# Second layer of a graph-network and expert kernel: transposes of normalized rows and of own rows change places in the hand-written order

## The chip, the cores and the metric

One core of a Trainium2 chip runs the kernel. Times are device microseconds (us) of that core, from its runs; the profile is one further execution with the hardware profiler on.

## What is computed

The input is x (6250 rows of 512), 100,000 edges (src, dst sorted by dst), and the weights. First two graph layers (GNN), then a mixture of 8 experts of which each row uses two:

```python
def _sage_layer(h, src, dst, W_self, W_neigh, b, n_nodes):
    agg = segment_sum(h[src], dst, num_segments=n_nodes)
    deg = segment_sum(ones_like(dst), dst, num_segments=n_nodes)
    h_neigh = agg / maximum(deg, 1.0)[:, None]
    return relu(h @ W_self + h_neigh @ W_neigh + b)

x = x + _L0_gnn_ref(_layernorm(x), src, dst, ...)      # two _sage_layer calls
x = x + _L0_ffn_ref(_layernorm(x)[None], ...)[0]       # Wg logits, top 2 of 8, experts
```

## The kernel before, in words

All engines run from one hand-written order. The rows of the graph are cut into 49 tiles of 128 (here called groups or tiles, `g`). A tile's edges lie in a window of 17 blocks of 128 edges (`ST = 17`), some 16 of them new. For each block GpSimd gathers 128 rows of 2 KB from DRAM into a ring of 28 slots (`SLOTS`, L732, `store_all<-h_scratch,srcT` in the second layer, `store_all<-xn_scratch,srcT` in the first). VectorE writes a 0/1 selection matrix per block (L1344), and TensorE multiplies it with the gathered rows (L1800 high half, L1801 low half; in the first layer also L1798 for the degree) and so sums a tile's neighbours in PSUM. L1807 closes a tile and raises the semaphore `node`.

SyncE passes on what the ring needs: for each landed block it raises `arr` (L615), and once per four blocks it waits until TensorE has used up the oldest ones (L624, semaphore `seg`, which each L1801 raises) and raises `slot` (L625), on which GpSimd waits before every fourth gather. A gather thus starts only when the block that had its slot has been multiplied and SyncE has seen it.

The other work of a tile is hung into this stream. `layer()` walks over the 17 places of a tile, `for k in range(ST + 1)`, and at place k first issues the functions of `hooks[k]`, each for the tile `d` back, and then the sums of block k. Every engine has its own table of hooks. The functions that matter here, in the second layer (`l == 1`):

- own rows: `load_self` (ScalarE queue, L899) loads the 128 own rows; `self_t_t` (TensorE, L1816) transposes them into the PSUM bank `sT_p`; `self_hi` (ScalarE, L950) and `self_lo` (VectorE, L1367) split them into `sT`; `dense(0..3)` (TensorE, L1836 for the bias, L1770 `wts,sT`) multiply them.
- neighbours: `evac` (ScalarE, L943, waits for `node`), `agg_t` (TensorE, L1824), `agg_hi` (L955), `agg_lo` (L1373), `dense(4..7)` (L1770 `wts,aT`) in the tile after.
- `residual`, `stats`, `moments` (VectorE, L1387, L1392, L1396), `sqrt2` (ScalarE, L971), `scale`, `offset` (VectorE, L1400, L1404) and `norm2` (ScalarE, L978) make the normalized rows two tiles back.
- `xT_t` (TensorE, L1852) transposes the normalized rows of three tiles back into `xT_p`, which is the same PSUM bank as `sT_p`; `xT_copy` (ScalarE, L984) empties it; `logits` (TensorE, L1861) multiplies by Wg; VectorE finds the two experts (L1409 to L1453); `prefix` (TensorE, L1875), `places` and others (VectorE, L1443 on) and `place_ids` (TensorE, L1882) number the rows.

Because the bank is shared, `self_t_t` waits for `xTc` (L984 of an earlier tile) and `xT_t` waits for `selfLo` (L1367):

```python
sT_p = xT_p
# self_t_t
if l == 1 and not (isinstance(n, int) and n < 3):
    pe.wait_ge(S["xTc"], n - 2)
# xT_t
pe.wait_ge(S["selfLo"], min(n + 3, NT) if isinstance(n, int) else n + 3)
```

In the kernel before, own rows are transposed at place 1, the normalized rows at place 5. After the last tile `drain()` finishes the work of the last tiles in an order of its own. The expert stage, which fills the time from about 2576 us on, has no hooks.

Of the kernel before, what the change touches and what calls it, by code (L numbers as in the profile page):

```python
# [40 lines left out]
KC = D // P  # L41
NT = -(-N // P)
# [50 lines left out]
def build(nc, x, src, dst, w_self1, w_neigh1, b1, w_self2, w_neigh2, b2, Wg, W1, eb1, W2, eb2, gamma, beta, out):  # L93
# [6 lines left out]
    with ExitStack() as ctx:  # L100
# [731 lines left out]
        def _(act):  # L832
# [43 lines left out]
            for l in range(2):  # L876
                S = L[l]
# [108 lines left out]
                def drain(z):  # L986
                    p = z % 2
                    evac(z, p)
                    self_hi(z, p)
                    xT_copy(z - 2, p)  # L990
                    agg_hi(z, p)
                    load_x(z, p)
                    sqrt2(z - 1, 1 - p)
                    store_res(z - 1, 1 - p)
                    norm2(z - 1, 1 - p)
                    store_norm(z - 1, 1 - p)
                    xT_copy(z - 1, 1 - p)
                    sqrt2(z, p)
                    norm2(z, p)
                    store_norm(z, p)  # L1000
                    xT_copy(z, p)
                    store_res(z, p)

                hooks = {1: [(evac, 1)], 3: [(self_hi, 1)], 4: [(load_self, 0)], 9: [(agg_hi, 1)]}
                if l == 0:
                    hooks.update({8: [(relu, 2)], 12: [(store_res, 2)]})
                else:
                    hooks.update({8: [(xT_copy, 3)], 10: [(store_res, 2), (load_x, 1)], 11: [(sqrt2, 2)], 14: [(norm2, 2)],
                                  16: [(store_norm, 2)]})
                layer(act, l, hooks, early={0: [load_raw], 13: [expert_hi], 17: [store_split]} if l == 0 else None,  # L1010
                      drain=drain if l else None)
# [75 lines left out]
        def _(dve):  # L1087
# [215 lines left out]
            for l in range(2):  # L1303
                S = L[l]
# [220 lines left out]
                    assert kg[0] == GATED - 1  # L1525
                    dve.sem_inc(s_gate, 1)

                hooks = {0: [(next_iota, 0)], 4: [(self_lo, 1)], 11: [(agg_lo, 1)]}
                if l == 0:
                    hooks.update({0: [(degree, 1), (over_degree, 1), (next_iota, 0)], 10: [(low_half, 2)]})  # L1530
                else:
                    hooks[4].insert(0, (one_hot(1), 4))
                    hooks[11] += [(scale, 2), (offset, 2)]
                    hooks.update({1: [(places, 4), (positions, 4), (whole, 4)], 2: [(row_of, 4), (row_float, 4), (column, 4)],
                                  3: [(one_hot(0), 4)], 5: [(spares, 4)], 8: [(residual, 2)], 9: [(stats, 2)],
                                  10: [(moments, 2)], 12: [(logits, 3), (largest, 3)], 13: [(experts, 3), (numbers, 3)],
                                  14: [(masks, 3), (others, 3)]})

                def listing(n, p):
                    for f in (whole, row_of, row_float, column, one_hot(0), one_hot(1)):  # L1540
# [196 lines left out]
        def _(pe):  # L1737
# [41 lines left out]
            for l in range(2):  # L1779
# [29 lines left out]
                def self_t_t(n, p):  # L1809
                    pe.wait_ge(S["self"], n * 16 + 16)  # L1810
                    pe.wait_ge(S["selfLo"], n)
                    if l == 1 and not (isinstance(n, int) and n < 3):
                        pe.wait_ge(S["xTc"], n - 2)
                    for k in range(KC):
                        for h in range(2):
                            i = pe.matmul(sT_p[:, k * P:(k + 1) * P], self_t[:, h * D + k * P:h * D + (k + 1) * P],  # L1816
                                          down[l][:], start=h == 0, stop=h == 1)
                    i.then_inc(S["selfT"], 1)
# [28 lines left out]
                def xT_t(n, p):  # L1847
                    pe.wait_ge(S["xn2"], n + 1)
                    pe.wait_ge(S["xTc"], n)
                    pe.wait_ge(S["selfLo"], min(n + 3, NT) if isinstance(n, int) else n + 3)  # L1850
                    for k in range(KC):
                        i = pe.transpose(xT_p[:, k * P:(k + 1) * P], xn2_t[:, k * P:(k + 1) * P], ident[:])  # L1852
                    i.then_inc(S["xT"], 1)
# [37 lines left out]
                if l == 1:  # L1891
# [1 line left out]
                    pe.wait_ge(L[0]["rdeg0"], NT)  # L1893
                    pe.wait_ge(s_b1P, 2)
                    pe.wait_ge(s_bound, SCALED)
                hooks = {1: [(self_t_t, 1)], 7: [(agg_t, 1)]}
                hooks.update({2 * k: [(dense(KC + k), 2)] for k in range(KC)})
                hooks.update({9 + 2 * k: [(dense(k), 1)] for k in range(KC)})
                if l == 1:
                    hooks.update({5: [(xT_t, 3)], 8: [(place_ids, 4)], 17: [(prefix, 3)]})  # L1900
                    hooks[11].append((logits, 3))

                def drain(z):
                    p = z % 2
                    self_t_t(z, p)
                    for k in range(KC, 2 * KC):
                        dense(k)(z - 1, 1 - p)
                    agg_t(z, p)
                    place_ids(z - 3, 1 - p)
                    xT_t(z - 2, p)  # L1910
                    for k in range(KC):
                        dense(k)(z, p)
                    logits(z - 2, p)
                    for k in range(KC, 2 * KC):
                        dense(k)(z, p)
                    prefix(z - 2, p)
# [92 lines left out]
```

## Time and profile before

| | us |
|---|---|
| median of 3 runs | 3277.72 (3276.55 to 3278.86) |
| the profiled execution | 3297.89 |
| its span, first to last instruction | 3296.1 |
| first layer, first to last gather | 122.9 to 1294.4 |
| second layer, first to last gather | 1330.1 to 2515.1 |
| granted TensorE clock, mean | 0.894 of full speed |

TensorE is busy for 79% of the span, GpSimd 61%, VectorE 42%, ScalarE 25%; the transfers keep the 16 DMA engines busy at a mean rate of 201 GB/s. Two kinds of waits stand out on TensorE and GpSimd inside the layers: "PE ps L1852 <- DVE sT L1367", and "POOL store_all L732 <- SPq L625". A time in brackets behind an instruction is how long its engine sat idle before it, and the name behind the arrow what ended that; "issue" means that the profile shows no releaser, "remote" that the signal came from nothing it could name.

### The profile page before, as it was taken

To read this page: it belongs to the slowest core of one execution; us is meant where nothing else is said; L and a number is where in the kernel's file an instruction comes from. 1 tells how busy PE (TensorE), PEld (TensorE's weight loads), DVE (VectorE), ACT (ScalarE), POOL (GpSimd) and SP (SyncE) were. 2 spreads that over 40 slices of the span, in tenths; PEclk is the share of its full clock that TensorE was granted. 3 is DMA by queue.
4 is the path that set the end of the run, shared out by engine and by line. 5 is a ranking of instruction groups with operands and counts; after the bars stand their busy time and mean duration, and the time that the engine had idled before them with its cause. 6 is when DMAs were issued, how large, how long until landed. Compare 5 with 4: busy or idle time off the path is not lost.

```text
span 3296.1 us, 57381 instructions
## 1 busy us (share of the span) xinstructions
PE 2592.6 (79%) x12092; PEld 1614.5 (49%) x12093; DVE 1397.6 (42%) x3740; ACT 839.6 (25%) x1611; POOL 2004.7 (61%) x2229
## 2 busy tenths in 40 slices
PE   0178878778887788478878778777788799999997
PEld 0034444444443344245444444444445577777775
DVE  8513222222222222134344444343344666766665
ACT  6301111111111111011111111111111455555554
POOL 0366666666666664566666666666663466666665
PEclk9978888888888898778888988888899899999998
DMA  7567888878887665677777777677775566656643
GB/s 278 191 200 252 256 270 261 264 252 272 257 260 219 195 199 155 221 212 213 219 214 223 212 213 220 206 211 221 213 221 169 137 158 141 129 105 134 135 78 64
DMA packets 239301, 663.45 MB, mean 201 GB/s; under 512 B 47224, under 2 KB 48818, under 8 KB 236168
## 3 DMA queue, kind: packets, MB, share of 16 engines
q0 software_dynamic: 151472, 464.79, 51.4%
q10 hardware_dynamic: 62388, 128.09, 11.3%
q1 hardware_dynamic: 25380, 69.89, 6.6%
q8 instruction: 21, 0.34, 0.0%
q14 instruction: 40, 0.33, 0.0%
HBM read 550.93 MB, written 111.69 MB: 201 GB/s over the span
## 4 chain that ended last, share of the span: by engine, by line
PE 59%; issue 17%; another core or an unknown queue 9%; DVE 6%; ACT 3%; DVEq 2%; DMA 1%; ACTq 1%; SPq 0%; POOL 0%; POOLq 0%
PE ps L1770 31%; PE ps L1800 10%; PE ps L1801 9%; PE ps L1824 1%; PE ps L1934 1%; PE ps L1946 1%; PE ps L1816 1%; PE ps L1852 1%; ACT store_all L861 1%; PE ps L1836 1%; DMA wts<-expert_weights_scratch 1%; PE ps L1861 1%; DVE sT L1367 1%; DVEq L393 1%
## 5 line engine op out<-in xcount | busy, mean ns | idle before, releaser
L732 POOL DMA_INDIRECT store_all<-xn_scratch,srcT x782 | 779.7, 997 | 511.3 <-issue 213.7
L732 POOL DMA_INDIRECT store_all<-h_scratch,srcT x782 | 755.8, 967 | 464.6 <-SPq L625 215.5
L1800 PE MATMUL ps<-store_all,sel 128*128 x1680 | 700.0, 417 | 95.9 <-issue 76.5
L1801 PE MATMUL ps<-store_all,sel 128*128 x1680 | 702.0, 418 | 56.3 <-issue 54.7
L1770 PE MATMUL ps<-wts,aT 128*128 128x512 f32 x1176 | 470.9, 507 | 87.0 <-issue 84.3
L1770 PE MATMUL ps<-wts,sT 128*128 128x512 f32 x1176 | 414.6, 460 | 20.1 <-issue 19.7
L1344 DVE TENSOR_TENSOR sel<-iota_g,dstT 128x384 f16<-128x384 f32 (+2 forms) x602 | 306.0, 527 | 157.9 <-remote 60.1
L943 ACT ACTIVATE of_experts<-ps,rdeg 128x512 f32<-128x512 f32 x98 | 67.4, 687 | 1115.4 <-remote 762.1
L1770 PEld LDWEIGHTS ps<-wts,aT 128*128 128x128 f32 x1176 | 249.6, 220 | 194.8 <-issue 142.7
L1800 PEld LDWEIGHTS ps<-store_all,sel 128*128 128x128 f16 x1680 | 179.8, 107 | 298.2 <-issue 236.1
L1770 PE MATMUL ps<-wts,m_hT 128*128 (+1 forms) x1224 | 313.3, 404 | 5.4 <-DVE m_hT L1646 4.5
L1770 PE MATMUL ps<-wts,m_xT 128*128 (+1 forms) x1224 | 311.2, 403 | 4.5 <-DVE m_xT L1589 3.5
L1770 PEld LDWEIGHTS ps<-wts,sT 128*128 128x128 f32 x1176 | 220.6, 195 | 117.8 <-issue 59.6
L1770 PEld LDWEIGHTS ps<-wts,m_hT 128*128 128x128 f32 x1224 | 222.7, 188 | 74.9 <-issue 28.2
L1770 PEld LDWEIGHTS ps<-wts,m_xT 128*128 128x128 f32 x1224 | 223.2, 189 | 51.7 <-issue 5.5
L1801 PEld LDWEIGHTS ps<-store_all,sel 128*128 128x128 f16 x1680 | 169.5, 101 | 124.4 <-issue 92.5
L1798 PE MATMUL ps<-up_col,sel 128*128 128x2 f16 x840 | 149.6, 178 | 87.1 <-DVE sel L1344 52.1
L778 POOL DMA_INDIRECT out<-store_all,idx_s x102 | 165.4, 1622 | 86.4 <-issue 73.0
L1798 PEld LDWEIGHTS ps<-up_col,sel 128*128 128x128 f16 x840 | 88.6, 105 | 255.1 <-issue 222.7
L1354 DVE TENSOR_SCALAR deg_m<-ps 128x1 f32<-128x1 f32 x49 | 7.7, 158 | 461.6 <-remote 405.7
L761 POOL DMA_INDIRECT store_all<-xn_scratch,idx_x x105 | 106.0, 1009 | 123.4 <-PE ps L1934 103.4
L1031 ACT ACTIVATE store_all<-ps,b1T 128x128 f32<-128x128 f32 x408 | 116.4, 368 | 234.4 <-issue 167.2
(296 smaller groups left out, 3162.1 us busy)
## 6 DMA issues: line engine op xcount, KB each, us to landing
expert_weights_scratch<-w_both ACTq DMA_DIRECT2D x64, 512.0 KB
wts<-expert_weights_scratch SPq DMA_DIRECT2D x64, 512.0 KB
store_all<-in_L_ffn_W ACTq DMA_DIRECT2D x64, 256.0 KB
of_experts<-xn_scratch ACTq DMA_DIRECT2D x49, 256.0 KB
of_experts<-h_scratch ACTq DMA_DIRECT2D x49, 256.0 KB
store_all<-in_x ACTq DMA_DIRECT2D x49, 256.0 KB
store_all<-xn_scratch,srcT POOLq DMA_INDIRECT x782
store_all<-h_scratch,srcT POOLq DMA_INDIRECT x782
```

The source lines that it names most:

```text
L393: return eng.value_load(cell, min_val=0, max_val=top)
L732: pool.indirect_dma_start(rows[:, t % SLOTS, :], None, rows_d, bass.IndirectOffsetOnAxis(ap=srcT[:, t:t + 1], axis=0)).then_inc(s_rows[t % ...
L761: pool.indirect_dma_start(m_x2[:, half], None, xn2_d, bass.IndirectOffsetOnAxis(ap=idx_x[:, half:half + 1], axis=0)) \
L778: pool.indirect_dma_start(out, bass.IndirectOffsetOnAxis(ap=idx_s[:, half:half + 1], axis=0), m_y2[:, half], None, compute_op=ALU.add).the ...
L861: i = act.activation(to, xj, ACT.Identity, bias=ln_b[c % 2][pn, j:j + 1], scale=ln_r[c % 2][pn, j:j + 1])
L943: act.activation(agg_s[:], agg_p[p], ACT.Identity, scale=by[:, g:g + 1] if isinstance(g, int) else by[:, bass.ds(g, 1)]).then_inc(S["evac" ...
L1031: i = act.activation(m_hr[:, k, :], mhT_p[:, k * P:(k + 1) * P], ACT.Relu, bias=bias)
L1344: dve.tensor_tensor(sel[:, s:s + w, :], iota_g[:, p, :].unsqueeze(1).to_broadcast([P, w, P]), dstT[:, bass.ds(t, w)].unsqueeze(2).to_broad ...
L1770: i = pe.matmul(out_ap, lhs[:, a, k, :], w[:, b, k, :], start=start and k == chunks[0] and (a, b) == (0, 0), stop=stop and k == chunks[-1] ...
L1798: pe.matmul(deg_p[p], sel[:, s, :], up_col[:], start=k == 0, stop=False)
L1800: pe.matmul(agg_p[p], sel[:, s, :], row[:, 0:D], start=k == 0, stop=False)
L1801: pe.matmul(agg_p[p], sel[:, s, :], row[:, D:2 * D], start=False, stop=False) \
```

## The change

The tables of hooks are changed, in both layers where they share a table, and the two waits on the shared PSUM bank are swapped to match. TensorE: in the second layer `xT_t` goes from place 5 to 1, `logits` from 11 to 7, `place_ids` from 8 to 9; in both layers `self_t_t` from 1 to 5, `agg_t` from 7 to 8, `dense(0..3)` from 9, 11, 13, 15 to 10, 12, 14, 16. ScalarE and VectorE follow: `xT_copy` 8 to 4, `self_hi` 3 to 7, `load_self` 4 to 8, `agg_hi` 9 to 10, `self_lo` 4 to 8, `agg_lo` 11 to 12, with `scale` and `offset` behind it, the expert choice a place earlier. No instruction is added or removed in a tile.

```diff
# ScalarE
-                hooks = {1: [(evac, 1)], 3: [(self_hi, 1)], 4: [(load_self, 0)], 9: [(agg_hi, 1)]}
+                hooks = {1: [(evac, 1)], 7: [(self_hi, 1)], 8: [(load_self, 0)], 10: [(agg_hi, 1)]}
                 if l == 0:
-                    hooks.update({8: [(relu, 2)], 12: [(store_res, 2)]})
+                    hooks.update({9: [(relu, 2)], 12: [(store_res, 2)]})
                 else:
-                    hooks.update({8: [(xT_copy, 3)], 10: [(store_res, 2), (load_x, 1)], 11: [(sqrt2, 2)], 14: [(norm2, 2)],
+                    hooks[10] += [(store_res, 2), (load_x, 1)]
+                    hooks.update({4: [(xT_copy, 3)], 11: [(sqrt2, 2)], 14: [(norm2, 2)],
                                   16: [(store_norm, 2)]})
# VectorE
-                hooks = {0: [(next_iota, 0)], 4: [(self_lo, 1)], 11: [(agg_lo, 1)]}
+                hooks = {0: [(next_iota, 0)], 8: [(self_lo, 1)], 12: [(agg_lo, 1)]}
...
-                    hooks[4].insert(0, (one_hot(1), 4))
-                    hooks[11] += [(scale, 2), (offset, 2)]
+                    hooks[8].append((residual, 2))
+                    hooks[12] += [(scale, 2), (offset, 2), (experts, 3), (numbers, 3)]
...
# TensorE
-                    if l == 1 and not (isinstance(n, int) and n < 3):
-                        pe.wait_ge(S["xTc"], n - 2)
+                    if l == 1 and not (isinstance(n, int) and n < 2):
+                        pe.wait_ge(S["xTc"], n - 1)
...
-                    pe.wait_ge(S["selfLo"], min(n + 3, NT) if isinstance(n, int) else n + 3)
+                    pe.wait_ge(S["selfLo"], min(n + 2, NT) if isinstance(n, int) else n + 2)
...
-                hooks = {1: [(self_t_t, 1)], 7: [(agg_t, 1)]}
+                hooks = {5: [(self_t_t, 1)], 8: [(agg_t, 1)]}
                 hooks.update({2 * k: [(dense(KC + k), 2)] for k in range(KC)})
-                hooks.update({9 + 2 * k: [(dense(k), 1)] for k in range(KC)})
+                hooks.update({10 + 2 * k: [(dense(k), 1)] for k in range(KC)})
                 if l == 1:
-                    hooks.update({5: [(xT_t, 3)], 8: [(place_ids, 4)], 17: [(prefix, 3)]})
-                    hooks[11].append((logits, 3))
+                    hooks.update({1: [(xT_t, 3)], 7: [(logits, 3)], 9: [(place_ids, 4)], 17: [(prefix, 3)]})
```

`drain()` of ScalarE and TensorE is put into the same order: `xT_t` and `xT_copy` of the third tile from the end come first, before the own rows of the last tile.

TensorE, one tile of the second layer's loop, before (L1816 own rows' transposes, L1852 normalized rows', L1770 products, L1824 neighbours' transposes, L1861 logits; the rows L1800 and L1801 of the 17 blocks lie between):

```order
L1816 MATMUL ps<-down,of_experts 128x128 x8
...
L1770 MATMUL ps<-wts,aT 128x512 x3
...
L1852 MATMUL ps<-ident,store_all 128x128 x4
...
L1824 MATMUL ps<-ident,of_experts 128x128 x4
...
L1882 MATMUL ps<-w_both,oh_r 128x400
...
L1836 MATMUL ps<-bias,one 128x512
L1770 MATMUL ps<-wts,sT 128x512 x3
...
L1861 MATMUL ps<-wg_s,store_all 128x8 x4
```

The same tile with the change:

```order
L1852 MATMUL ps<-ident,store_all 128x128 x4
...
L1770 MATMUL ps<-wts,aT 128x512 x3
...
L1816 MATMUL ps<-down,of_experts 128x128 x8
...
L1861 MATMUL ps<-wg_s,store_all 128x8 x4
...
L1824 MATMUL ps<-ident,of_experts 128x128 x4
...
L1882 MATMUL ps<-w_both,oh_r 128x400
...
L1836 MATMUL ps<-bias,one 128x512
L1770 MATMUL ps<-wts,sT 128x512 x3
```

L1852 and L1816 have changed places, and the logits stand four places earlier.

ScalarE, the same tile, before (L943 evacuates the neighbours' sums, L950 is the own rows' copy, L899 the load of the next own rows, L984 the copy of the transposed normalized rows):

```order
L943 ACTIVATE of_experts<-ps,rdeg 128x512
L950 ACTIVATE sT<-ps 128x512
...
L899 DMA of_experts<-h_scratch 128x1024
...
L984 ACTIVATE store_all<-ps 128x512
L955 ACTIVATE aT<-ps 128x512
```

and with the change:

```order
L943 ACTIVATE of_experts<-ps,rdeg 128x512
...
L984 ACTIVATE store_all<-ps 128x512
L950 ACTIVATE sT<-ps 128x512
...
L899 DMA of_experts<-h_scratch 128x1024
L955 ACTIVATE aT<-ps 128x512
```

L984 now stands directly behind L943; what TensorE waits for before the second use of the bank is L984 alone, where it was L950 on ScalarE and then L1367 on VectorE.

## Rows read from the trace of the kernel before

**Rows 1.** The page: its first line, and the second layer's gathers
```profile
span 3296.1 us, 57381 instructions
...
L732 POOL DMA_INDIRECT store_all<-h_scratch,srcT x782 | 755.8, 967 | 464.6 <-SPq L625 215.5
```

**Rows 2.** Waits of TensorE, second layer, 1500.1 to 2479.8 (us, times, longest)
```profile
PE ps L1852 <- DVE sT L1367: 135.4, 33, 5.9
```

**Rows 3.** Busy time by stretch: two of 40 tiles, two of one tile
```profile
core 0: us, PE busy (x) PEld busy (x) DVE busy (x) ACT busy (x) POOL busy (x), PEclk, DMA share, GB/s
288.20:1253.00 964.80, 770.10 (x3619) 403.72 (x3618) 255.06 (x517) 155.16 (x230) 639.51 (x642) 0.85 0.78 245
1500.10:2479.80 979.70, 766.46 (x3534) 459.44 (x3533) 401.39 (x1366) 143.09 (x240) 619.40 (x644) 0.89 0.73 215
1299.80:1315.20 15.40, 15.40 (x91) 8.74 (x91) 2.48 (x6) 3.04 (x5) 0.00 (x0) 1.00 0.12 35
2522.20:2538.80 16.60, 16.60 (x89) 10.43 (x88) 6.75 (x27) 3.60 (x6) 0.00 (x0) 1.00 0.21 64
```

**Rows 4.** Line 1807, which closes a tile, in each layer's stretch of 40 tiles
```profile
L1807 PE MATMUL ps<-zero_row,zero x41: 160/245/245, 288.0 to 1252.7; 2*128 2x2 f32 x41
...
L1807 PE MATMUL ps<-zero_row,zero x41: 265/266/369, 1500.1 to 2479.7; 2*128 2x2 f32 x41
```

**Rows 5.** Timeline of the second layer, 1905 to 1924 us (start, us)
```profile
1905.91 0.82 ACT L978 ACTIVATE store_all<-x_t,nmr,rstd 128x512 f32<-128x512 f32 x1 [0.43 <-issue]
...
1913.11 0.27 PE L1807 MATMUL ps<-zero_row,zero 2*128 2x2 f32 x1
...
1914.56 0.61 PE L1816 MATMUL ps<-down,of_experts 128*128 128x128 bf16 x8
...
1916.72 0.56 DVE L1344 TENSOR_TENSOR sel<-iota_g,dstT 128x384 f16<-128x384 f32 x1 [2.36 <-PE ps L1801]
...
1917.94 0.38 PE L1801 MATMUL ps<-store_all,sel 128*128 x1
...
1919.56 0.69 ACT L943 ACTIVATE of_experts<-ps,rdeg 128x512 f32<-128x512 f32 x1 [12.83 <-remote]
...
1921.13 0.60 ACT L950 ACTIVATE sT<-ps 128x512 fp32r<-128x512 f32 x1 [0.88 <-remote]
...
1921.76 0.69 DVE L1367 TENSOR_TENSOR sT<-ps,sT 128x512 fp32r<-128x512 f32 x1 [0.44 <-ACT sT L950]
...
1922.60 1.08 PE L1852 MATMUL ps<-ident,store_all 128*128 128x128 f32 x4 [4.27 <-DVE sT L1367]
...
1923.48 0.63 PE L1800 MATMUL ps<-store_all,sel 128*128 x1
```

**Rows 6.** Timeline of GpSimd in the second layer
```profile
1909.42 0.94 POOL L732 DMA_INDIRECT store_all<-h_scratch,srcT  x1 [2.09 <-SPq L625]
1910.66 0.95 POOL L732 DMA_INDIRECT store_all<-h_scratch,srcT  x1 [0.30 <-issue]
...
1918.40 0.94 POOL L732 DMA_INDIRECT store_all<-h_scratch,srcT  x1 [0.30 <-issue]
1921.63 0.94 POOL L732 DMA_INDIRECT store_all<-h_scratch,srcT  x1 [2.29 <-SPq L625]
...
1933.82 0.94 POOL L732 DMA_INDIRECT store_all<-h_scratch,srcT  x1 [2.01 <-SPq L625]
```

**Rows 7.** Timeline of GpSimd in the first layer
```profile
758.54 0.94 POOL L732 DMA_INDIRECT store_all<-xn_scratch,srcT  x1 [2.04 <-SPq L625]
...
770.51 0.95 POOL L732 DMA_INDIRECT store_all<-xn_scratch,srcT  x1 [1.69 <-SPq L625]
...
782.55 0.94 POOL L732 DMA_INDIRECT store_all<-xn_scratch,srcT  x1 [2.13 <-SPq L625]
```

**Rows 8.** Longest wait of TensorE, first layer, 288.2 to 1253 us
```profile
PE ps L1770 <- issue: 66.9, 100, 3.5
```

**Rows 9.** Timeline of TensorE in the first layer
```profile
753.74 0.38 PE L1800 MATMUL ps<-store_all,sel 128*128 x1 [1.29 <-issue]
```

**Rows 10.** Wait of GpSimd for a free slot, second layer, 1500.1 to 2479.8 us
```profile
POOL store_all L732 <- SPq L625: 186.7, 82, 3.9
```

**Rows 11.** The same wait in the first layer, 288.2 to 1253 us
```profile
POOL store_all L732 <- SPq L625: 150.6, 73, 3.2
```

More of the change, by code:

```diff
@@ L988, in drain @@
                     evac(z, p)
+                    xT_copy(z - 2, p)
                     self_hi(z, p)
-                    xT_copy(z - 2, p)
                     agg_hi(z, p)
@@ L1531, in _ @@
                 else:
-                    hooks[4].insert(0, (one_hot(1), 4))
-                    hooks[11] += [(scale, 2), (offset, 2)]
+                    hooks[8].append((residual, 2))
+                    hooks[12] += [(scale, 2), (offset, 2), (experts, 3), (numbers, 3)]
                     hooks.update({1: [(places, 4), (positions, 4), (whole, 4)], 2: [(row_of, 4), (row_float, 4), (column, 4)],
-                                  3: [(one_hot(0), 4)], 5: [(spares, 4)], 8: [(residual, 2)], 9: [(stats, 2)],
-                                  10: [(moments, 2)], 12: [(logits, 3), (largest, 3)], 13: [(experts, 3), (numbers, 3)],
-                                  14: [(masks, 3), (others, 3)]})
+                                  3: [(one_hot(0), 4)], 4: [(one_hot(1), 4)], 5: [(spares, 4)], 9: [(stats, 2)],
+                                  10: [(moments, 2)], 11: [(logits, 3), (largest, 3)], 13: [(masks, 3), (others, 3)]})
                 def listing(n, p):
@@ L1895, in _ @@
                     pe.wait_ge(s_bound, SCALED)
-                hooks = {1: [(self_t_t, 1)], 7: [(agg_t, 1)]}
+                hooks = {5: [(self_t_t, 1)], 8: [(agg_t, 1)]}
                 hooks.update({2 * k: [(dense(KC + k), 2)] for k in range(KC)})
-                hooks.update({9 + 2 * k: [(dense(k), 1)] for k in range(KC)})
+                hooks.update({10 + 2 * k: [(dense(k), 1)] for k in range(KC)})
                 if l == 1:
-                    hooks.update({5: [(xT_t, 3)], 8: [(place_ids, 4)], 17: [(prefix, 3)]})
-                    hooks[11].append((logits, 3))
+                    hooks.update({1: [(xT_t, 3)], 7: [(logits, 3)], 9: [(place_ids, 4)], 17: [(prefix, 3)]})
                 def drain(z):
                     p = z % 2
-                    self_t_t(z, p)
+                    xT_t(z - 2, p)
                     for k in range(KC, 2 * KC):
                         dense(k)(z - 1, 1 - p)
+                    self_t_t(z, p)
                     agg_t(z, p)
+                    logits(z - 2, p)
                     place_ids(z - 3, 1 - p)
-                    xT_t(z - 2, p)
                     for k in range(KC):
                         dense(k)(z, p)
-                    logits(z - 2, p)
                     for k in range(KC, 2 * KC):
```

## The prediction

> **What bounds the kernel now.** I read the page first, then the waits of TensorE, then busy time by stretch, and last the timeline of one tile. The page gives the second layer's 782 gathers 755.8 us of work and 464.6 us of idle time before them, of which 215.5 us end with SyncE's L625, the signal that slots of the ring are free [rows 1]. So GpSimd doesn't set the pace by its own work: it waits for slots, and slots are freed by what TensorE has multiplied. TensorE's largest wait in the second layer is the one that the change is about: L1852, the transposes of the normalized rows, stood 33 times for L1367, the own rows' low half, in 40 tiles, 135.4 us together, 4.1 us each [rows 2]. At first sight this is worth 4% of the kernel.
>
> Three readings speak against it.
>
> First, the two layers keep one pace. From the closing of one tile to the closing of the fortieth after it, L1807 needs 1252.7 - 288.0 = 964.7 us in the first layer and 2479.7 - 1500.1 = 979.6 us in the second [rows 4]: 24.1 and 24.5 us a tile. But the first layer has no L1852 and no such wait. In its place TensorE there loses time with no releaser named: 66.9 us before L1770 alone in 40 tiles [rows 8], or 1.29 us before an L1800 in the middle of a tile [rows 9]. TensorE is busy for 770 of 965 us and for 766 of 980 us [rows 3]: the same idle share, once without and once with the wait that goes. The last tile of each layer, for which no gather runs any more (GpSimd 0.00), takes 15.4 and 16.6 us, all of it TensorE's work [rows 3]. So it isn't the work of a tile that makes 24 us, and in a tile without gathers neither is the chain over L1367.
>
> Second, GpSimd starts eight gathers 1.25 us apart (1909.42, 1910.66, ...) and then waits 2.0 to 2.3 us: the bursts begin at 1909.42, 1921.63 and 1933.82, 12.2 us apart [rows 6], and in the first layer at 758.54, 770.51 and 782.55, 12.0 us apart [rows 7]. Two bursts of eight are the 16 new blocks of a tile: 24 us, in both layers, whatever TensorE does between.
>
> Third, TensorE's signals arrive late, and they arrive when GpSimd pauses. L1807 closes the tile at 1913.11 + 0.27, but ScalarE's L943, which waits for just that, starts at 1919.56, 6.2 us later; VectorE's L1344 waits for the last L1801 of the tile until 1916.72; the own rows are transposed by 1914.56 + 0.61, and their copy L950 starts only at 1921.13 [rows 5]. The last gather of the burst starts at 1918.40 and ends at 1919.34; L943, L950 and the next burst (1921.63) all follow within 2.3 us [rows 5, 6]. I read this as a cycle: a burst holds back TensorE's signals, the missing signals stop SyncE and so GpSimd, the pause lets the signals through, and the next burst starts. The wait before L1852 is then a symptom. The copies cost 0.60 + 0.69 us; the other 5 us of the path from L1816 to L1852 are the signal that is held back. The Trainium skill, "Perfetto Trace Analysis", section "Tensor Engine Instruction (MATMUL, LD_WEIGHTS)", says that the end of a matmul in a profile is estimated and that the signal leaves only after PSUM has acknowledged the writes; it would allow TensorE to be still at work in part of the idle 4.27 us, which lowers what can be won.
>
> **The change part by part.** The sum is made against the profiled execution, 3297.9 us (span 3296.1, 1.8 us around it); it lies 20.2 us above the median of the runs, 3277.7, and I take differences over unchanged.
>
> 1. L1852 at place 1, L1816 at place 5 (second layer). The same eight plus four matmuls, so no work is added. What stands between the two uses of the bank is now L984 (0.60 us, the same size as L950) in place of L950 and L1367. By the timeline: L943 at 1919.56 as before, since it waits for L1807; L984 at about 1921.13, ended by 1921.73; L1816 at about 1921.9 where L1852 started at 1922.60. The wait shrinks from 4.3 to about 3.6 us and goes to L1816. That is 0.7 x 33 = 23 us of TensorE's idle time, if nothing else sets the pace; 0 if the burst cycle does.
> 2. What that is worth under the cycle: the second layer's tile is 24.5 - 24.1 = 0.4 us longer than the first's, GpSimd's waits for slots are 186.7 us against 150.6 [rows 10, 11]. The most that a better order can bring, if it makes the second layer as quick as the first, is 0.4 x 49 = 18 us. The least is a sixth of it (0.7 of 4.3 us of the wait go), 3 us. I take 5, near the lower end, because most of the wait stays by step 1.
> 3. Logits at place 7, expert choice a place earlier: VectorE's short operations run beside TensorE; only a slack grows, 0 us. Bounds 0 and -2 us, by L1875's short waits.
> 4. Own rows' products at 10 to 16, `self_hi`, `self_lo`, `load_self` four places on, in both layers. The chain from L1816 to the first product has 5 places where it had 8; TensorE needs 24.1 / 17 = 1.4 us for a place, and the copies 0.60 + 0.69. The load on ScalarE's queue keeps its 14 places. Covered, 0 us; if the cover goes it is the third rival.
> 5. `agg_t`, `agg_hi`, `agg_lo` one place on, in both layers: their consumer stands at place 0 of the next tile, 0 us. `norm2` and its chain wait behind `residual`, now behind `self_lo`; L978 starts at 1905.91 and TensorE closes the tile at 1913.11 [rows 5], so a microsecond or two more are covered; its reader L1852 has come four places nearer.
> 6. Drain: once, some 37 us long, the chain of the last tile unchanged; 0 to -2 us, taken as 0.
>
> Sum: -5 us: 3293 profiled, **3273 us** as a median. Bounds of this case: -18 with a few us of noise in the tiles with an extra block, and +6: 3260 to 3284.
>
> **The rivals.**
>
> *TensorE sets the pace after all.* For it: SyncE does wait for TensorE's L1801, and 135 us are idle. Were TensorE 4 us ahead in every tile, SyncE could free a third batch of slots before the signals stop, and a burst had 12 gathers: 12 x 1.25 + 2.2 = 17.2 us, 1.43 us a gather against 12.2 / 8 = 1.53. Over 782 gathers 72 us: **3206**. Its ends are the 23 us of step 1, 3254, and the full 135.4, 3142. Against it: the first layer, which has no such wait, has bursts of eight too. 22%.
>
> *The clock comes back as well.* After the wait an L1800 takes 0.63 us where the L1801 before it took 0.38 [rows 5], that is 1.2 and not 2.4 GHz; the mean granted clock of the layer is 0.89 [rows 3]. Without the wait, TensorE would stay at the high level and win more than the wait itself; then GpSimd's own pace is the floor: 782 x 1.25 = 978 us where the gathers now take 2515.1 - 1330.1 = 1185, so 207 us less, **3070**. Against it: the first layer, without this wait, has the lower clock, 0.85 [rows 3]. 4%. The Trainium skill, "TensorE: Matmul & The Clock Gate", section "HAM oscillation — how this bites in real kernels", has this rule, that recurring idle gaps throttle TensorE anew each time and cost more than their own length; by it the change would be worth more than its waits.
>
> *The normalized rows come too late (slower).* L1852 is now wanted at place 1 instead of 5, directly after the tile's closing. If the second burst of a tile holds back L1824's signal, L955 waits for it on ScalarE, and behind it in the queue stand L971 and L978: they would start with the next pause, some 6 us late as L943 does, against a slack of 1913.11 - 1906.73 = 6.4 us before the tile closes. The path decides from 6.4 us of delay on; a little beyond it costs TensorE 1 us a tile, 43 us over the tiles that have the step: **3321**, between 3285 and 3360. The same would show as a wait of L1770 `wts,sT` for L1367. For it: held signals cost 6.2 us in one place already. Against: a tile needs these rows once, and the pause comes before its end. 16%.
>
> *The change doesn't do what it says.* The full wait moves from L1852 to L1816: it is in the main case, at its upper end.
>
> **How the numbers follow.** The main case has 58%. A difference of 0.2%, 6.6 us, is about what a measurement of this kernel can tell from none; of the main case 17 points lie beyond it on the fast side (a gain nearer 18 than 3 us), 39 within, 2 beyond it on the slow side. Faster 0.17 + 0.22 + 0.04 = 0.43, same 0.39, slower 0.02 + 0.16 = 0.18. The range 3195 to 3302 leaves out the clock rival (4), a quarter of the first rival (6) and half of the third (8), together 18%.
>
> **What would show it.** Right: "L1852 <- L1367" gone, in its place a wait of L1816 for L984 or time without a releaser of 100 us and more; bursts of eight gathers about 12 us apart in the second layer; tiles of 24.1 to 24.5 us; L943 still some 6 us behind L1807. Wrong: bursts of 12 or more, or tiles under 23.5 us (TensorE set the pace); L1852 waiting for L978, or L1770 for L1367, by 1 us and more a tile (the slower rival); a granted clock of 0.95 in the layer (the clock). If the layer gets shorter by over 18 us while the bursts stay at eight, my reading of the cycle has failed.

## The result and the profile after

The changed kernel takes 3272.15 us (median of 12 runs, 3266.38 to 3282.36), the kernel before took 3278.96 beside it (12 runs, 3274.54 to 3284.32). The ratio is 0.9979, 95% interval 0.9970 to 0.9988: 6.8 us less. A second comparison (experiment e11 below) gave 0.9985, 0.9974 to 0.9996. In the medians that is 4.4 us less. So the change is a small gain, some 4 to 7 us, against 135 us of waits that it was aimed at.

The profiled execution of the changed kernel took 3273.04 us, its span 3271.3. That is 25 us less than the one of before and not 6.8: the execution profiled before lay 20 us above the median that stood beside it. Differences between these two traces are therefore read as shares and as kinds of wait, and lengths are compared within one comparison, further down.

The page of the changed kernel, its first line and the second layer's gathers, as [rows 1]:

```profile
span 3271.3 us, 57381 instructions
...
L732 POOL DMA_INDIRECT store_all<-h_scratch,srcT x782 | 761.4, 974 | 437.1 <-issue 212.5
```

TensorE's waits in some 40 tiles of the second layer (1490 to 2460 us; total, times, longest), as [rows 2]:

```profile
PE ps L1770 <- issue: 38.2, 28, 4.2
PE ps L1824 <- issue: 22.7, 37, 1.6
PE ps L1800 <- issue: 21.5, 30, 1.9
PE ps L1816 <- ACT store_all L984: 20.6, 13, 5.4
PE ps L1801 <- issue: 18.1, 26, 1.7
PE ps L1816 <- issue: 11.0, 6, 2.8
...
PE ps L1875 <- DVE out_s L1454: 4.0, 3, 1.6
```

The row of 135.4 us is gone. 15% of it (20.6 us) is the same wait for the bank in its new place, L1816 for L984. Most of the rest has no releaser named, and stands at L1770, L1824, L1800 and L1801. At three of these the first layer had it all along: before the change 66.9 us at L1770, 41.8 at L1800 and 34.2 at L1801, but 0.8 at L1824.

Busy time by stretch, the last tile of the second layer, then 40 tiles of the second layer and 40 of the first, as [rows 3]; and the line that closes a tile in the same 40 tiles of the second, as [rows 4]:

```profile
core 0: us, PE busy (x) PEld busy (x) DVE busy (x) ACT busy (x) POOL busy (x), PEclk, DMA share, GB/s
2492.50:2509.10 16.60, 16.60 (x89) 10.31 (x89) 6.64 (x27) 3.60 (x6) 0.00 (x0) 1.00 0.21 64
...
1486.90:2440.90 954.00, 795.13 (x3533) 456.51 (x3533) 385.46 (x1365) 142.98 (x240) 623.25 (x640) 0.87 0.72 220
291.70:1243.80 952.10, 749.18 (x3619) 401.20 (x3618) 256.65 (x517) 155.16 (x230) 632.88 (x641) 0.85 0.79 248
```

```profile
L1807 PE MATMUL ps<-zero_row,zero x41: 159/266/266, 1486.7 to 2440.7; 2*128 2x2 f32 x41
```

Here one can do the account of the 135.4 us. Before, the 40 tiles held 766.5 us of TensorE's work and 979.7 - 766.5 = 213.2 us of idle time. Now it is 795.1 of work and 158.9 idle. Of the wait that went, 213.2 - 158.9 = 54.4 us are gone as idle time, and the other 81.0 are idle elsewhere. Of those 54.4, 28.7 came back as busy time: 3533 matmuls now fill 0.225 us each, 3534 filled 0.217. The smaller part of that is slower matmuls. Taken one by one, with their overlaps, they last 0.395 us on average after 0.391, 1% more, at a granted clock of 0.87 after 0.89. The rest is that fewer of them overlap: the profile's busy time counts overlapping matmuls once, and each gap between two of them ends an overlap (3323 pairs overlap, 3396 did). What is left is 25.7 us of length, 0.64 us a tile, and a good part of that is the long execution profiled before. Both layers now take the same 23.8 us a tile.

GpSimd's waits for a free slot in the second layer, same stretch, as [rows 10]:

```profile
POOL store_all L732 <- issue: 176.0, 571, 1.2
POOL store_all L732 <- SPq L625: 159.8, 79, 2.8
```

The wait for slots is 159.8 us in 79 pauses where it was 186.7 in 82. Counted from the timeline over the whole layer, 70 of 89 bursts still have eight gathers and 12 have twelve; before it was 81 and 4 of 97.

The ring has a second condition. SyncE frees the slots of four blocks only after it has passed on the landing of a block that comes `LAG` = 20 blocks later (`forward()`, L629), and the ring has 28 slots, so every group of four gathers also needs the landing of the gather eight before it. Bursts of eight could come from that alone. SyncE's own waits, same stretch, speak against it:

```profile
SPq L624 <- PE ps L1801: 259.2, 72, 7.4
SPq L624 <- remote: 147.7, 32, 7.4
SPq L615 <- DMA store_all<-h_scratch,srcT: 12.7, 11, 2.3
```

It stands 406.9 us at L624, for TensorE's signal that the blocks are used, and 12.7 us for landings. In 69 of GpSimd's 76 pauses from 1500 to 2400 us SyncE had stood over 2 us at L624 just before it freed the slots.

One tile in the timeline of the changed kernel, 1911 to 1931 us, as [rows 5, 6] (start, duration, engine, line):

```profile
1911.93 0.16 PE L1807 MATMUL ps<-zero_row,zero 2*128 2x2 f32 x1 [0.81 <-issue]
1912.53 0.94 POOL L732 DMA_INDIRECT store_all<-h_scratch,srcT  x1 [1.93 <-SPq L625]
1912.80 0.69 ACT L943 ACTIVATE of_experts<-ps,rdeg 128x512 f32<-128x512 f32 x1 [4.49 <-DMA xn_scratch<-store_all]
...
1915.13 1.06 PE L1852 MATMUL ps<-ident,store_all 128*128 128x128 f32 x4
...
1919.76 0.60 ACT L984 ACTIVATE store_all<-ps 128x512 f32<-128x512 f32 x1 [6.27 <-remote]
...
1920.50 0.61 PE L1816 MATMUL ps<-down,of_experts 128*128 128x128 bf16 x8 [1.12 <-ACT store_all L984]
...
1926.69 0.95 POOL L732 DMA_INDIRECT store_all<-h_scratch,srcT  x1 [0.30 <-issue]
1929.60 0.18 PEld L1824 LDWEIGHTS ps<-ident,of_experts 128*128 128x128 f32 x1 [1.30 <-issue]
1929.80 0.60 ACT L950 ACTIVATE sT<-ps 128x512 fp32r<-128x512 f32 x1 [9.44 <-remote]
...
1930.23 0.94 POOL L732 DMA_INDIRECT store_all<-h_scratch,srcT  x1 [2.60 <-SPq L625]
```

This tile closes at the end of a pause of GpSimd, and its signal is quick: L943 starts 0.7 us behind L1807. The next signal falls into a burst of twelve gathers: L1852 ends at 1916.19, its copy L984 starts at 1919.76, 3.6 us late. The third falls there too: L1816 ends at 1921.11, and L950 starts at 1929.80, 8.7 us later and after the burst's last gather has ended (1927.64). So in this tile a signal arrives late in a burst, whichever transposes stand first. It is not so in every tile: over 42 tiles of the second layer L943 starts 2.0 us behind L1807 in the median, over 5 us in 4 of them (before the change 2.1 us, and 11).

### The profile page after: what moved, and what is told of

It is laid out like the page before. It is cut to its first block, busy times and chain, and to the rows that moved or that the text cites. A ratio compares the mean times of both kernels' runs of the same rounds, so it can differ in the third digit from the quotient of the medians.

```text
span 3271.3 us, 57381 instructions
## 1 busy us (share of the span) xinstructions
PE 2605.6 (80%) x12092; PEld 1613.9 (49%) x12093; DVE 1383.8 (42%) x3740; ACT 839.7 (26%) x1611; POOL 2004.4 (61%) x2229
## 4 chain that ended last, share of the span: by engine, by line
PE 53%; issue 17%; another core or an unknown queue 15%; DVE 5%; ACT 4%; ACTq 3%; DVEq 1%; POOL 1%; DMA 0%; SPq 0%; POOLq 0%
PE ps L1770 30%; PE ps L1800 7%; PE ps L1801 7%; PE ps L1933 1%; PE ps L1945 1%; PE ps L1816 1%; PE ps L1824 1%; DVE sel L1345 1%; ACT store_all L861 1%; PE ps L1861 1%; ACTq L941 1%; PE ps L1836 1%; DVEq L393 1%; ACTq L926 1%
## 5 line engine op out<-in xcount | busy, mean ns | idle before, releaser
L1800 PE MATMUL ps<-store_all,sel 128*128 x1680 | 708.9, 422 | 96.4 <-issue 74.5
L1801 PE MATMUL ps<-store_all,sel 128*128 x1680 | 708.0, 421 | 68.1 <-issue 66.6
L1770 PE MATMUL ps<-wts,sT 128*128 128x512 f32 x1176 | 453.2, 497 | 99.1 <-issue 59.6
L1770 PE MATMUL ps<-wts,aT 128*128 128x512 f32 x1176 | 445.7, 489 | 56.2 <-issue 55.3
L1800 PEld LDWEIGHTS ps<-store_all,sel 128*128 128x128 f16 x1680 | 182.6, 109 | 328.1 <-issue 277.1
L1770 PEld LDWEIGHTS ps<-wts,sT 128*128 128x128 f32 x1176 | 242.2, 214 | 205.6 <-issue 102.6
L1368 DVE TENSOR_TENSOR sT<-ps,sT 128x512 fp32r<-128x512 f32 x98 | 67.7, 691 | 604.0 <-issue 459.3
L1770 PE MATMUL ps<-wts,m_xT 128*128 (+1 forms) x1224 | 312.9, 404 | 6.9 <-DVE m_xT L1589 3.7
L1770 PE MATMUL ps<-wts,m_hT 128*128 (+1 forms) x1224 | 313.2, 404 | 5.8 <-DVE m_hT L1646 4.2
L1770 PEld LDWEIGHTS ps<-wts,aT 128*128 128x128 f32 x1176 | 236.9, 209 | 151.7 <-issue 95.2
L943 ACT ACTIVATE of_experts<-ps,rdeg 128x512 f32<-128x512 f32 x98 | 67.4, 687 | 883.2 <-remote 468.4
L1770 PEld LDWEIGHTS ps<-wts,m_hT 128*128 128x128 f32 x1224 | 222.6, 188 | 75.5 <-issue 28.8
L1770 PEld LDWEIGHTS ps<-wts,m_xT 128*128 128x128 f32 x1224 | 224.4, 190 | 54.6 <-issue 8.0
L1801 PEld LDWEIGHTS ps<-store_all,sel 128*128 128x128 f16 x1680 | 171.5, 102 | 113.3 <-issue 91.9
L950 ACT ACTIVATE sT<-ps 128x512 fp32r<-128x512 f32 x98 | 58.5, 597 | 614.2 <-remote 564.5
```

What stands on the lines that cost most here:

```text
L943: act.activation(agg_s[:], agg_p[p], ACT.Identity, scale=by[:, g:g + 1] if isinstance(g, int) else by[:, bass.ds(g, 1)]).then_inc(S["evac" ...
L1368: dve.tensor_tensor(sT[:, 1].rearrange("p k n -> p (k n)"), sT_p, sT[:, 0].rearrange("p k n -> p (k n)").bitcast(F32), ALU.subtract).then_ ...
L1770: i = pe.matmul(out_ap, lhs[:, a, k, :], w[:, b, k, :], start=start and k == chunks[0] and (a, b) == (0, 0), stop=stop and k == chunks[-1] ...
L1800: pe.matmul(agg_p[p], sel[:, s, :], row[:, 0:D], start=k == 0, stop=False)
L1801: pe.matmul(agg_p[p], sel[:, s, :], row[:, D:2 * D], start=False, stop=False) \
```

## The experiments

In each of four comparisons the kernels ran on one chip beside the kernel before; its median was 3305.6, 3294.3 (one run), 3280.4 and 3281.1 us. So times are compared only within one, and a kernel with a single run is known no better than the runs of one kernel scatter, some 8 us either way. "Layer" below is the time from a layer's first gather to its last, and "tile" the mean of 40 tiles between closings, as in [rows 4].

### First comparison: which part of the change acts

**e1**, the kernel before, profiled again.

> The kernel before, profiled once more beside the changed one, since its profiled execution was 20 us above the median of its runs. Burst cycle: layer 2's tile 24.0 to 24.2 us between line 1807's records (it was 24.5), layer 1's 23.9 to 24.1, gathers again in bursts of eight about 12 us apart, L1852 waiting for L1367 some 130 us. TensorE sets the pace: layer 2's tile stays at 24.5, so that the changed kernel's 23.85 in its profile is a gain of 0.6 us a tile.

3303.67 us beside a median of 3305.64. Layers 1167.9 and 1188.4 us, tile 24.02 and 24.46.

**e2**, the second layer changed alone:

```diff
-                hooks = {5: [(self_t_t, 1)], 8: [(agg_t, 1)]}
+                hooks = {5: [(self_t_t, 1)], 8: [(agg_t, 1)]} if l else {1: [(self_t_t, 1)], 7: [(agg_t, 1)]}
...
-                hooks.update({10 + 2 * k: [(dense(k), 1)] for k in range(KC)})
+                hooks.update({(10 if l else 9) + 2 * k: [(dense(k), 1)] for k in range(KC)})
```

and the tables of ScalarE and VectorE likewise.

> The new order in the second layer alone; the first layer has the order of before. If the gain of the change comes from the second layer (the removed wait): ratio 0.998 to 0.9965, as quick as the changed kernel or up to 5 us quicker, since the changed first layer showed a new wait of L1770 for L1368 (29.4 us in 40 tiles). If it comes from the first layer: ratio 1.000.

**e3** is the reverse, the first layer changed alone.

> The new order in the first layer alone, the second as before. If the second layer brings the gain: ratio 0.999 to 1.001. If the first layer's spacing of the products brings it: 0.998. If the new wait for L1368 costs what it shows: 1.001 or more.

e2 took 3292.85 us, ratio 0.9961 (0.9948 to 0.9975); e3 3307.64, ratio 1.0006 (0.9995 to 1.0017). The second layer makes the whole gain that can be measured: 1174.0 us in e2, under the 1188.4 and 1179.1 of the two kernels of this comparison that leave it in its old order (e1, e3). Their difference of 9 us is also how far one profile's layer can be trusted. The first layer gains nothing, and its profile has a new row. Here are TensorE's waits for the own rows' copies in 40 tiles of the first layer, first of e3 and then of the changed kernel; e1 and e2, with the old order there, have no such row:

```profile
PE ps L1772 <- DVE sT L1368: 48.0, 12, 7.0
```

```profile
PE ps L1770 <- DVE sT L1368: 29.4, 10, 6.9
```

That is the cover of the own rows' chain, which I had put at "Covered, 0 us": with five places between L1816 and the first product instead of eight, every fourth tile has a signal late enough to stop TensorE, for 3 to 4 us. It costs e3 no time that can be measured (its interval leaves room for 5.6 us): like the wait that was removed, the wait that was added hardly counts.

Busy time by stretch of e1 and then of e2, 900 us of the second layer each, shows the same account as above, now within one comparison:

```profile
1500.00:2400.00 900.00, 709.69 (x3234) 426.76 (x3233) 367.22 (x1243) 131.93 (x221) 570.78 (x589) 0.88 0.71 214
```

```profile
1500.00:2400.00 900.00, 751.82 (x3279) 430.08 (x3278) 354.82 (x1267) 132.39 (x223) 583.35 (x597) 0.86 0.71 217
```

At 24.46 and 24.14 us a tile this is 19.3 us busy and 5.2 idle in e1, 20.2 and 4.0 in e2: of 1.2 us of idle time saved in a tile, 0.9 came back as busy time. As above, little of that is slower matmuls (0.400 us each after 0.396, granted clock 0.86 after 0.88) and most of it fewer overlaps.

### Slower gathers

**e4** (first comparison): a small operation of GpSimd ahead of each gather of the second layer. It is built on the changed kernel, as e5 to e9 are.

```diff
+                        pool.memset(spare[:, t:t + 1], 0.0)
```

> The changed kernel with one tiny GpSimd memset ahead of each of the second layer's 782 gathers; call what it adds to the spacing of two gathers d (I guess 0.1 to 0.2 us). Burst cycle: a burst is eight times (1.25 + d) plus the pause of 2 us, so the second layer grows by nearly 782 d, 80 to 150 us, though GpSimd waits for slots for over 150 us there. TensorE sets the pace: GpSimd's waits shrink from 160 us by the same amount and the layer keeps its 1161 us from first to last gather within 20.

3309.05 us beside 3305.64 (one run). The dose failed: the gathers stand 1.254 us apart as before, so the small operation fits into the 0.30 us that lie between two gathers anyway. Still the second layer took 1186.9 us, 13 more than in e2, which has the same order there. One profile doesn't carry that difference, and the run doesn't decide the question.

**e5** (second comparison) makes it larger, 128x256 elements, and waits for the end of the one before:

```diff
+                        alone(pool, s_spare, t)
+                        pool.memset(spare[:], 0.0).then_inc(s_spare, 1)
```

> The changed kernel with a larger memset (128 x 256) ahead of each gather of the second layer, and a wait for the one before, since the tiny one fell into the 0.3 us between two gathers and cost nothing. It should add d = 0.2 to 0.4 us to the spacing of 1.25 us. Burst cycle: each burst of eight grows by 8 d, the layer from first to last gather by nearly 782 d, 150 to 300 us, and the pause of about 2 us stays. TensorE sets the pace: the pauses (160 us in the layer) take it up, 0 us at d = 0.2, 150 at d = 0.4.

3291.34 us beside 3294.27 (one run each). GpSimd's waits, 1500 to 2480 us, as [rows 10]:

```profile
POOL store_all L737 <- issue: 66.5, 371, 1.8
POOL store_all L737 <- POOL spare L736: 47.0, 267, 0.4
POOL spare L736 <- SPq L627: 27.9, 31, 1.3
POOL store_all L737 <- SPq L627: 7.3, 4, 1.9
```

The gathers are 1.443 us apart, 0.19 more, which is 148 us for 782 of them. The layer took 1187.6 us, against 1161 to 1180 in the changed kernel and the other experiments with the new order that put nothing before the gathers (e2, e6 to e11): 7 to 27 us longer. The rest was paid by the pauses. They fell from some 165 us in 90 to 42 us in 30, and most bursts grew to between 16 and 31 gathers. My cycle, a burst of eight plus a fixed pause, forecast the full 148 us; it fell here.

**e12** (fourth comparison, on e2) does the same in both layers with 128x128 elements.

```diff
+                    alone(pool, s_spare, l * TT + t)
+                    pool.memset(spare[:], 0.0).then_inc(s_spare, 1)
```

> The kernel of e2 with a memset of 128 x 128 and the wait for the one before ahead of each gather, in both layers: spacing about 1.33 us instead of 1.25. At 1.25 us a tile had 20.0 us of GpSimd's own and 3.9 of pauses, at 1.44 us (e5) 23.1 and 0.9, both near 24. If GpSimd's rate is what slows TensorE, and more than in proportion, a rate between is quicker: 21.3 us and 1 us of pauses, tile 22.3, ratio to before 0.94 to 0.96. If TensorE's progress under gathers is 24 us a tile at any rate: the pauses take up the difference (about 2.7 us a tile), tile 24.0 to 24.2, ratio 0.996 to 1.000 as e2. If each slows the other: 1.00 to 1.01.

3347.34 us, ratio 1.0212 (1.0198 to 1.0226). GpSimd's waits in its second layer, 1500 to 2480 us:

```profile
POOL spare L735 <- SPq L627: 95.9, 56, 2.3
POOL store_all L736 <- issue: 73.1, 442, 1.9
POOL store_all L736 <- POOL spare L735: 47.4, 186, 0.5
POOL store_all L736 <- SPq L627: 9.7, 5, 1.9
```

The gathers are 0.08 us further apart (1.333), 125 us over both layers. Against e2's 0.9961 the kernel lost 2.5%, 82 us: two thirds of it. In the two profiles each layer is 28 us longer than e2's, 56 together. The time is beyond all three cases of the expectation. Fewer bursts are of eight (24 of 72) and most of the others longer, but the pauses of 2 us stayed, 71 in the layer. So a spacing of 1.33 costs more than one of 1.44 did. I can't explain that; the two differ in the size of the operation, in the first layer's order and in whether the first layer has the operation, and only e12 was timed in several runs. With e4 it hints that an operation of GpSimd before a gather costs something besides the spacing. Neither a fixed pause per burst (125 us) nor free room between the gathers (nothing lost) fits both.

### TensorE's work

**e6**, 12 small matmuls more in each tile of the second layer:

```diff
-                    for k in range(KC):
+                    for k in [*range(KC)] * 4:
```

> The changed kernel with the transposes of L1852 issued four times over instead of once (same result): 12 more of 0.11 us at the full clock, 1.3 us of TensorE work a tile in the second layer. Burst cycle: the second layer keeps its length from first to last gather (1161 to 1175 us) within 15. TensorE sets the pace: 1.3 x 49 = 64 us more.

**e7**, 8 of a tile's 24 matmuls of the large product less (of its three terms the one with the low halves of the rows is left out):

```diff
-                    for a, b in ((0, 0), (1, 0), (0, 1)):
+                    for a, b in ((0, 0), (0, 1)) if few else ((0, 0), (1, 0), (0, 1)):
```

> The changed kernel without the products of the low halves of the rows (aT and sT, low) in the second layer: 8 of 24 products of a tile, 0.22 us each, are left out. 1.8 us of TensorE work a tile. Burst cycle: second layer 1150 to 1175 us from first to last gather, bursts mostly of eight. TensorE sets the pace: 1.8 x 49 = 86 us less, about 1085, with bursts of 12 and more.

e6 took 3291.92 us, e7 3272.26 (one run each, beside 3294.27). Busy time by stretch, 900 us of the second layer, e6 first:

```profile
1500.00:2400.00 900.00, 761.35 (x3696) 475.26 (x3695) 368.42 (x1264) 132.41 (x222) 574.45 (x591) 0.91 0.70 215
```

```profile
1500.00:2400.00 900.00, 684.16 (x2997) 375.29 (x2997) 368.52 (x1282) 133.63 (x226) 581.12 (x600) 0.85 0.72 218
```

Between the two lie 12 + 8 matmuls a tile. TensorE is busy for 24.39 x 761.35 / 900 = 20.6 us of a tile in e6 and 24.03 x 684.16 / 900 = 18.3 in e7; if its work set the pace, these 2.4 us were 116 us over 49 tiles. The kernels differ by 20 us (one run each, against a scatter of some 8 us), their tiles by 24.39 - 24.03 = 0.36 us. Where the work grew, the idle time shrank and the clock rose to 0.91; where work was left out, TensorE stood idle longer (per tile 24.03 x (1 - 684.16 / 900) = 5.8 us) and the clock fell to 0.85. The amount of TensorE's work doesn't set the pace. That is less than to say that TensorE doesn't: SyncE waits for its L1801 all the same, and what makes TensorE stand idle some 4 to 6 us a tile with no releaser named stays open.

### Bytes, rows and signals

**e8** gathers pieces of 1 KB instead of rows of 2 KB in the second layer (they are other data than the rows asked for, and the other half of each slot keeps old data), **e9** gathers 64 rows where 128 are due (third comparison):

```diff
-                        rows[:, t % SLOTS, :], None, rows_d,
+                        rows[:, t % SLOTS, 0:D] if half else rows[:, t % SLOTS, :], None,
+                        rows_d.rearrange("n (h d) -> (n h) d", h=2) if half else rows_d,
```

```diff
+                    n = P // 2 if l == 1 else P
...
-                        rows[:, t % SLOTS, :], None, rows_d,
-                        bass.IndirectOffsetOnAxis(ap=srcT[:, t:t + 1], axis=0)).then_inc(s_rows[t % FLY], 16)
+                        rows[0:n, t % SLOTS, :], None, rows_d,
+                        bass.IndirectOffsetOnAxis(ap=srcT[0:n, t:t + 1], axis=0)).then_inc(s_rows[t % FLY], 16)
```

> The changed kernel with gathers of 1 KB instead of 2 KB a row in the second layer (the low half of a slot is not gathered, and the rows are other ones): the same 782 instructions of 0.95 us on GpSimd, half the bytes. If the bytes on their way hold back TensorE's signals: L943 follows L1807 within 1 us, bursts get longer, the layer falls by 80 us or more towards 782 x 1.25 = 978. If GpSimd's issuing does it, whatever the bytes: the layer keeps 1161 to 1175 us, and the bursts of eight.

> The changed kernel with gathers of 64 rows instead of 128 in the second layer (slot partitions 64 to 127 are not gathered, so the sums are of other rows): half the bytes and half the descriptors, still 782 instructions. The burst cycle as I put it has fallen with e5 (GpSimd 0.19 us slower a gather, pauses 42 us, layer only 14 to 26 us longer), and bytes alone do nothing (e8). If it is the number of descriptors and packets in flight that holds TensorE's signals: tile 20 us or less, layer under 1000 us. If it is something of TensorE's own order (its signals, its chains): tile 24 us as ever.

e8 3276.58 us beside 3294.27, e9 3278.45 beside 3280.36 (one run each). Busy time by stretch, e8 first:

```profile
1500.00:2400.00 900.00, 745.13 (x3313) 434.22 (x3313) 369.65 (x1279) 134.00 (x225) 583.76 (x600) 0.88 0.44 131
```

```profile
1500.00:2400.00 900.00, 732.13 (x3302) 425.51 (x3301) 366.78 (x1271) 133.44 (x224) 560.36 (x599) 0.89 0.44 131
```

The rate falls from 220 to 131 GB/s, the DMA engines' share from 0.72 to 0.44. The tile takes 24.11 and 24.12 us, no less than in the changed kernel. In e9 a gather comes 0.04 us sooner (1.208 us apart), and the pauses take it back: 202 us in the layer, 2.17 each. Neither bytes nor the number of rows sets the 24 us.

**e10** (on e2) lets TensorE raise the signal of its segment matmuls once per window of columns, 6 times a tile instead of 17, in both layers; **e11** is the changed kernel again, both in the third comparison.

```diff
+                    i = pe.matmul(agg_p[p], sel[:, s, :], row[:, D:2 * D], start=False, stop=False)
...
+                    elif k % SELW == SELW - 1 or k == ST - 1:
+                        i.then_inc(S["seg"], k % SELW + 1)
```

> The kernel of e2 (new order in the second layer alone) with TensorE raising seg once per three blocks by three (places 2, 5, 8, 11, 14, and by two at 16) instead of at each of 17, in both layers: 11 fewer signals a tile of some 28, the same matmuls, consumers told up to two places later. If TensorE's signals are what goes slowly (1.44 us apart where they lag): tile 20 to 22 us in both layers, ratio to before 0.93 to 0.97. If not: ratio 0.994 to 1.002, the later slots costing a little.

> The changed kernel once more, on the chip of e10 and beside it. If the change's gain is small but there: ratio 0.9965 to 0.999, and e2's order (second layer only, 0.9961) is quicker by 2 to 6 us. If the 0.9979 was chance: 1.000.

e10 3275.58 us, ratio 0.9980 (0.9968 to 0.9991); e11 3275.95, ratio 0.9985 (0.9974 to 0.9996). No difference between them. Their first layers, e10's in the old order and e11's in the new, take 1158.1 and 1156.8 us: the new order gains nothing there. In e10's first layer bursts of 12 are the most frequent (30 of 71, and 12 of 16 gathers), yet its tile takes 23.86 us, and the changed kernel's 23.80 with mostly eights: a burst of twelve wins nothing. The number of signals isn't the cost either.

## Why the prediction came out right, and where its reasons did not

- **Direction and size of the sum.** -5 us was forecast, -6.8 and -4.4 came. The reason that carried it held: the wait before L1852 was a symptom, and both layers keep one pace. 135.4 us of wait went, and 3 to 5% of it is in the time. e6 and e7 show it without the change: 2.4 us of busy time a tile move the tile by 0.36. That the size fits so well is in part luck: 5 was picked out of 3 to 18 for a reason (step 1) that fell.
- **Step 1.** "The wait shrinks from 4.3 to about 3.6 us and goes to L1816" fell: L1816 waits for L984 20.6 us in 13 tiles, not 3.6 in each. The rest turned into time without a releaser, spread over four lines, and busy time of matmuls that overlap less. That L984 can be late by a held signal, as L950 was, is right (3.6 us in the tile shown). The held signal was also read too small in the tile before: L950 starts 21.13 - 15.17 = 6.0 us behind L1816's end, not 5.
- **Step 2.** Both layers at one pace was the upper bound, 18 us; it is what the profile shows (23.8 and 23.85), and in the first comparison the second layer alone gained 12.8 us (3.9 per mille of 3305.6; its interval runs from 8 to 17). I took 5 for the part near the lower end. The term was under-sized there, and about right in the other comparisons: e10, with e2's order and fewer signals, gained 4.8 us. (Its 0.4 x 49 = 18 is 0.37 x 49; with 0.4 it would be 20.)
- **Step 4.** "Covered, 0" was wrong as to the wait: 15 to 55 us of it in 4 to 12 tiles of the first layer, in all nine profiles with the new order there (the changed kernel, e3 to e9, e11), none in those with the old one (before, e1, e2, e10, e12). As to the time it was 0 (e3: 1.0006).
- **The burst cycle**, my mechanism for the main case, fell in its form. Eight gathers and a fixed pause is neither a law (e5: bursts to 31, pauses down to a quarter) nor what makes the length (e10: bursts of twelve, same tile). What held is weaker: the tile takes 23.7 to 24.8 us whatever of GpSimd's spacing, TensorE's work, bytes, rows or signals is altered, and only while gathers run; the last tile, without them, takes 16.6 us, all of it TensorE's work. A lag of signals behind the matmuls is seen in the timelines. Which resource makes it is open. The traces show one thing beside it, in SyncE's own short operations on semaphores and registers. From 1500 to 2400 us of the changed kernel 297 of the 1363 that began while gathers followed each other took over 0.3 us (22%), and 4 of the 404 in pauses (1%); with gathers 1.33 and 1.44 us apart it is 14 and 8% (e12, e5). TensorE's own short operations show no such difference (4 and 7%), and e5's tile is no shorter (24.5 us). So SyncE is slower while gathers are issued, but that this makes the 24 us isn't shown, and no run here isolates it.
- **The rivals.** TensorE sets the pace (3206): as the sum of its work and waits it is refuted by the change itself and by e6 against e7. The clock comes back (3070): the contrary, the layer's clock went from 0.89 to 0.87, and by e7 it falls where TensorE has less to do. The Trainium skill, "TensorE: Matmul & The Clock Gate", section "HAM oscillation — how this bites in real kernels", has recurring idle gaps throttle TensorE anew each time, so that they cost more than their own length. Here taking such a wait away brought 4 to 7 us for 135, with the granted clock at 0.87 after 0.89: the idle time was spread out, not ended. The normalized rows come too late (3321): L1852 stood idle 2.1 us in all in 900 us of the second layer, for nothing of VectorE or ScalarE, as its group in the changed kernel shows (idle time in the last column):

```profile
L1852 PE MATMUL ps<-ident,store_all 128*128 128x128 f32 x152 | 26.7, 305 | 2.1 <-issue 2.0
```

  The other sign that I had named for it, a wait of L1770 for the own rows' copies, did come, mainly in the first layer (11.7 us in 5 tiles of e2's second), by way of the shorter cover, and cost nothing measurable.
- **The signs.** L1852's wait gone, over 100 us without a releaser at the heads listed, bursts of eight about 12 us apart, clock under 0.95: all seen. The tile of 23.85 us lies under the 24.1 to 24.5 forecast, above the 23.5 that would have meant TensorE. "L943 still some 6 us behind L1807" was not seen: the 6.2 us were those of one tile, and the second layer's median was 2.1 us already before and is 2.0 now (6 us is what the first layer has, 5.9 before and 4.1 after). And by the last sign, "shorter by over 18 us while the bursts stay at eight", my reading of the cycle fails in the two profiles first compared (1185.1 to 1161.1 us, 24 less), though within one comparison (e1, e2) it is 14.

Not tried: a bank of PSUM of its own for the normalized rows (none is free), a ring with more slots, smaller batches of freed slots, and SyncE's passing on of landings and of freed slots taken apart. The last three would test SyncE's part in the chain from TensorE to GpSimd, which no experiment here altered.

## What to carry to other kernels

Before a wait is valued at its length, look for a second stage with the same pace and without the wait: if it is there, the wait may be a symptom, worth a few per cent of itself as here. Make the account of a removed wait in three parts (idle elsewhere, more busy time for the same matmuls, shorter time); here, of 135 us, they were 81, 29 and 26 in the profiles, and the last was 4 to 7 in the medians. Two kernels that add and remove work on the suspected engine tell whether the amount of its work sets the pace, if what they would then differ by (116 us here) is far above the scatter of the runs.

## What the runs showed of the hardware

- A signal of TensorE reached ScalarE 0.7 us behind the modelled end of the matmul in a pause of GpSimd's gathers, and 3.6 and 8.7 us behind it in a burst. Over the tiles of a layer the median lag of L943 behind L1807 ran from 0.2 to 6.6 us in the fourteen profiles.
- A gather of 128 rows costs GpSimd 0.95 us and 0.30 us to the next one. A small operation fits into the 0.30 us without moving the gathers apart (e4); 64 rows instead of 128 save 0.04 us in all (e9).
- TensorE's busy time grew when idle time was taken away: 19.3 to 20.2 us a tile for the same matmuls (e1, e2), at a granted clock of 0.88 and 0.86, with each matmul 1% longer and fewer of them overlapping.
- A SyncE operation on a semaphore takes 17 ns in the median and up to 0.72 us while gathers are issued. L615 of the changed kernel, 1490 to 2460 us (shortest, median, longest, in ns):

```profile
L615 SPq EVENT_SEMAPHORE  x648: 3/17/719, 1494.6 to 2452.4; - x162
```

- With gathers 1.44 us apart GpSimd hardly paused (30 times), at 1.33 us 71 times and at 1.25 us some 90 times; the tile stayed between 23.8 and 24.8 us. This I had not expected and can't yet explain.
